# Routed experts: results and gates combined as fp16 high and low parts instead of float32

### Which function is being tuned?

```python
def _L2_ffn_ref(x, router_w, w1, b1, w2, b2):
    ...
    capacity = max(1, int(Sz * CAP_FACTOR / E) + 1)
    scores = jax.nn.softmax(jnp.einsum('bsd,ed->bse', x, router_w), axis=-1)
    scores_t = jnp.swapaxes(scores, 1, 2)
    gate_vals, sel_idx = jax.lax.top_k(scores_t, capacity)
    b_idx = jnp.arange(Bz)[:, None, None]
    tokens = x[b_idx, sel_idx]
    h = jnp.einsum('becd,edh->bech', tokens, w1) + b1[None, :, None, :]
    h = jax.nn.gelu(h, approximate=False)
    y = jnp.einsum('bech,ehd->becd', h, w2) + b2[None, :, None, :]
    gated = y * gate_vals[..., None]
    out = jnp.zeros_like(x).at[b_idx, sel_idx].add(gated)
    return out
...
x = x + jnp.tanh(g_ffn[2]) * _L2_ffn_ref(_layernorm(x, axis=-1), ...)
x = x + jnp.tanh(g_xattn[3]) * _L3_xattn_ref(_layernorm(x, axis=-1), ctx_1024, ...)
```

### What does the change do?

The turned results are kept as two fp16 parts: ScalarE writes the high part from PSUM, VectorE then subtracts it from the same PSUM bank and writes the low part. The turned gates are split likewise by GpSimd, chunk by chunk, after the experts' weights and ahead of the weights of the recurrent cell. The gates are scaled by 64 when they are picked, and the factor 1/64 goes into the layer's gate. TensorE takes three fp16 products (high-high and the two cross terms) where it took one float32 product. VectorE's order at the end is altered: low parts of entries stand ahead of each addition to `xT`, and the normalization's products come one chunk later.

```diff
--- before.py
+++ after.py
@@ -189,7 +189,7 @@
         F3 = sems("ffn3", "sel comp take best cand picked")
         X4 = sems("mlstm", "ctx_w peT_ps peT_act gate_ps absf lnf logf csum_ps aT_ps a cm "
                   "cmT_ps mld emx ones qblk qhalf khop_ps khop_act khop_dve cmblk qk d_ps d c h_ps h vin rs hn ht_ps y")
-        M5 = sems("moe5", "logit exp_in exp score scT_ps sel sel_ps ntok_ps ntok onehot gval xg_ps xg xg_lo gT_ps gT "
+        M5 = sems("moe5", "logit exp_in exp score scT_ps sel sel_ps ntok_ps ntok onehot gval xg_ps hi xg_lo gT_ps gT "
                   "ytok_ps ytok out_ps")
         X6 = sems("slot", "csq pn side_ps side sq sq_dve var rstd s_ps ein e attn "
                   "sum_ps rinv share rz_ps g_ps rz t n slots rest")
@@ -1916,11 +1916,20 @@
         h32_5 = small[:, 0:3 * EW].rearrange("p (s n) -> p s n", s=3)
         gval = work[:, B * SLOTS:2 * B * SLOTS].rearrange("p (b k) -> p b k", b=B)
         yT5 = work[:, B * SLOTS:2 * B * SLOTS].rearrange("p (b e k) -> p b e k", b=B, e=E)
-        ytok = work[0:SW, 2 * B * SLOTS:2 * B * SLOTS + 8 * ST * D].rearrange("p (b t d) -> p b t d", b=8, t=ST)
+        ytok = work[0:SW, 2 * B * SLOTS:2 * B * SLOTS + 8 * ST * D].bitcast(f16).rearrange("p (b r t d) -> p b r t d", b=8, r=2, t=ST)
         XG_END = 9 * D + 2 * F + E * EW
         xg = big[:, 9 * D + 2 * F:XG_END].bitcast(f16).rearrange("p (r e b k) -> p r e b k", r=2, e=E, b=B)
         W16_0, LO_0, PAIR_0 = E + FT, 2 * NT, 2 * NT
         gT = pe[0:SW, 2 * E * F:2 * E * F + B * ST * S].rearrange("p (b t s) -> p b t s", b=B, t=ST)
+        GW = BC * ST * S
+
+        def gates32(c):
+            return pe[0:SW, 2 * E * F + c * GW:2 * E * F + (c + 1) * GW]
+
+        def gates16(c):
+            at = gates32(c - 1) if c else vx[0:SW, 0:GW]
+            return at.bitcast(f16).rearrange("p (r k) -> p r k", r=2)
+
         GT_BANK = [(4, 6, 7)[b % 3] if b < 2 * BC else 6 + b % 2 for b in range(B)]
 
         def loaded5(e, j):
@@ -2036,6 +2045,12 @@
                     ins_ = pool.tensor_tensor(parts5(e, j)[:, 1, :], loaded5(e, j), parts5(e, j)[:, 0, :], SUB)
                 ins_.then_inc(M0["w16"], 1)
                 pool.wait_ge(M0["w16"], W16_0 + e + 1)
+            pool.wait_ge(M5["hi"], B)
+            pool.wait_ge(M5["gT"], B)
+            for c in range(NCH):
+                link(pool.tensor_copy(gates16(c)[:, 0, :], gates32(c)))
+                pool.tensor_tensor(gates16(c)[:, 1, :], gates32(c), gates16(c)[:, 0, :], SUB).then_inc(M0["w16"], 1)
+                pool.wait_ge(M0["w16"], W16_0 + E + c + 1)
             link(pool.tensor_scalar(gru_w[:, 3 * D:6 * D], gru_w[:, 3 * D:6 * D], W_UP, None, MUL))
             link(pool.tensor_copy(wh16[:, 0, :], gru_w[:, 3 * D:6 * D]))
             pool.tensor_tensor(wh16[:, 1, :], gru_w[:, 3 * D:6 * D], wh16[:, 0, :], SUB).then_inc(M0["w16"], 1)
@@ -2108,9 +2123,14 @@
                     te.wait_ge(M5["ytok"], b + 1)
                     if b == BC:
                         te.wait_ge(X6["side"], VG_0 + 3)
+                    if b % BC == 0:
+                        te.wait_ge(M0["w16"], W16_0 + E + b // BC + 1)
                     for j in range(ST):
-                        mm = te.matmul(bank(3 + b // BC)[:, (b % BC) * S:(b % BC + 1) * S], ytok[:, b % 8, j, :], gT[:, b, j, :],
-                                       start=(j == 0), stop=(j == ST - 1))
+                        at = ((b % BC) * ST + j) * S
+                        for n2, (p, q) in enumerate(PARTS):
+                            mm = te.matmul(bank(3 + b // BC)[:, (b % BC) * S:(b % BC + 1) * S], ytok[:, b % 8, p, j, :],
+                                           gates16(b // BC)[:, q, at:at + S], start=(j == 0 and n2 == 0),
+                                           stop=(j == ST - 1 and n2 == 2))
                     mm.then_inc(M5["out_ps"], 1)
                 if n >= 7 and n % BC == 3:
                     pe_cen(te, 6, (n - 7) // BC, bank(3 + (n - 7) // BC))
@@ -2173,8 +2193,7 @@
                 act.wait_ge(M5["ytok_ps"], b + 1)
                 if b >= 8:
                     act.wait_ge(M5["out_ps"], b - 7)
-                act.activation(ytok[:, b % 8, :, :], ps[0:SW, 512 * (b % 3):512 * (b % 3) + ST * D].rearrange(
-                    "p (t d) -> p t d", t=ST), ACT.Copy).then_inc(M5["ytok"], 1)
+                act.activation(ytok[:, b % 8, 0, :, :], results_ps(b), ACT.Copy).then_inc(M5["hi"], 1)
                 if b >= 8 and b % BC == 0:
                     act_square(act, 6, (b - 8) // BC, bank(3 + (b - 8) // BC))
                 if b >= 10 and b % BC == 2:
@@ -2185,10 +2204,18 @@
             act_update_w(act, 3, 4)
             act_rstd(act, link, 6, 3, bank(0))
 
+        def results_ps(b):
+            return ps[0:SW, 512 * (b % 3):512 * (b % 3) + ST * D].rearrange("p (t d) -> p t d", t=ST)
+
+        def dve_results_low(dve, b0, b1):
+            for b in range(b0, b1):
+                dve.wait_ge(M5["hi"], B + b + 1)
+                dve.tensor_tensor(ytok[:, b % 8, 1, :, :], results_ps(b), ytok[:, b % 8, 0, :, :], SUB).then_inc(M5["ytok"], 1)
+
         def act_high(act, c):
             for b in range(c * BC, (c + 1) * BC):
                 act.wait_ge(M5["xg_ps"], b + 1)
-                act.activation(xg[:, 0, :, b, :], bank(b % 4, SLOTS).rearrange("p (e k) -> p e k", e=E), ACT.Copy).then_inc(M5["xg"], 1)
+                act.activation(xg[:, 0, :, b, :], bank(b % 4, SLOTS).rearrange("p (e k) -> p e k", e=E), ACT.Copy).then_inc(M5["hi"], 1)
 
         def turned_gates(b):
             n = 512 * GT_BANK[b]
@@ -2228,7 +2255,7 @@
 
         def dve_low(dve, c):
             for b in range(c * BC, (c + 1) * BC):
-                dve.wait_ge(M5["xg"], b + 1)
+                dve.wait_ge(M5["hi"], b + 1)
                 dve.tensor_tensor(xg[:, 1, :, b, :], bank(b % 4, SLOTS).rearrange("p (e k) -> p e k", e=E), xg[:, 0, :, b, :],
                                   SUB).then_inc(M5["xg_lo"], 1)
 
@@ -2273,7 +2300,7 @@
             link(dve.tensor_scalar(run, src, -1.0, None, ALU.is_equal))
             link(dve.tensor_tensor_scan(first, run, zero, 0.0, ADD, MAX))
             link(dve.tensor_tensor(first, first, run, MUL))
-            dve.tensor_tensor(pick_b, run, scT, MUL).then_inc(M5["sel"], 1)
+            dve.scalar_tensor_tensor(pick_b, run, W_UP, scT, MUL, MUL).then_inc(M5["sel"], 1)
             dve.wait_ge(M5["sel_ps"], 1)
             dve_onehot(dve, 0)
             dve_onehot(dve, 1)
@@ -2309,16 +2336,19 @@
             link(dve.tensor_tensor(lnw6, wcols[:, COL_AT["gru_bi"][0]:COL_AT["gru_bi"][0] + 2],
                                    wcols[:, COL_AT["gru_bh"][0]:COL_AT["gru_bh"][0] + 2], ADD))
             link(dve.tensor_scalar(lnw6, lnw6, 0.5, None, MUL))
+            link(dve.tensor_scalar(up_g5, gt[:, 5:6], 1 / W_UP, None, MUL))
             link(dve.tensor_scalar(up_bh, col("gru_bh", 2), W_UP, None, MUL))
             loaded(dve, "later")
             dve.tensor_reduce(thr[:, 0:1], l3f_w[:, 0:F], AX, ADD, apply_absolute_value=True)
             dve.tensor_reduce(thr[:, 1:2], l3f_w[:, F:2 * F], AX, ADD, apply_absolute_value=True).then_inc(F7["thr"], 1)
             for c in range(NCH):
+                dve_results_low(dve, 4 * c + 2 if c else 0, min(4 * c + 6, B))
                 dve.wait_ge(M5["out_ps"], (c + 1) * BC)
-                dve.scalar_tensor_tensor(xT[:, cs(c)], bank(3 + c), gt[:, 5:6], xT[:, cs(c)], MUL, ADD).then_inc(s_x, 1)
-                if c:
-                    dve_normed(dve, 6, c - 1, bank(3 + c - 1))
-            dve_normed(dve, 6, NCH - 1, bank(3 + NCH - 1))
+                dve.scalar_tensor_tensor(xT[:, cs(c)], bank(3 + c), up_g5, xT[:, cs(c)], MUL, ADD).then_inc(s_x, 1)
+                if c >= 2:
+                    dve_normed(dve, 6, c - 2, bank(3 + c - 2))
+            for c in range(NCH - 2, NCH):
+                dve_normed(dve, 6, c, bank(3 + c))
 
 
 
@@ -2327,7 +2357,7 @@
 
         buf = [work[:, (2 + j) * T:(3 + j) * T] for j in range(4)]
         lnw6 = sm(2016, 2)
-        up_bh = sm(2018, 1)
+        up_bh, up_g5 = sm(2018, 1), sm(2019, 1)
         least = sm(1700, 2 * BC).rearrange("p (j b) -> p j b", j=2)
         total = sm(1708, 2 * BC).rearrange("p (j b) -> p j b", j=2)
         rc = sm(1716, NCH * BC).rearrange("p (c b) -> p c b", c=NCH)
@@ -2365,7 +2395,7 @@
                     te.wait_ge(X6["sq" if c % 2 == 0 else "sq_dve"], 2 * it + c // 2 + 1)
                     te.matmul(bank(c), mean_w, buf[0][:, cs(c)], start=True, stop=True).then_inc(X6["var"], 1)
                 if half == 0:
-                    te.wait_ge(M0["w16"], W16_0 + E + 1)
+                    te.wait_ge(M0["w16"], W16_0 + E + NCH + 1)
                     te.wait_ge(s_norm, NCH * 5)
                     pe_update_w(te, 4, len(VG_UNITS))
                 if half == 2 * ITERS:
```

### What did one profiled run look like?

One profiled execution on the slowest core, in us unless ns is written; L12 is line 12 of the kernel. 1 busy time (PEld: TensorE's weight loads), 2 busy tenths in 40 slices (PEclk: granted clock), 3 DMA queues, 4 the chain that ended last, 5 costly groups with the idle time before them and its releaser, 6 DMA issues.

```text
span 855.8 us, 13980 instructions
## 1 busy us (share of the span) xinstructions
PE 677.1 (79%) x5092; PEld 454.3 (53%) x5100; DVE 583.4 (68%) x1141; ACT 515.0 (60%) x1064; POOL 338.8 (40%) x365
## 2 busy tenths in 40 slices
PE   5559969148889994005899999999899999999987
PEld 5247837013345442003465795666568887777642
DVE  5669937348768771002699865888689823799988
ACT  5666623316667661002458747776588857889987
POOL 4776662742656667771002200000499701421100
PEclk8599969658999996556999999999799999999999
DMA  9326642110111111110220000002400000000001
GB/s 312 116 69 170 108 80 66 49 34 9 29 33 30 26 30 50 49 49 13 25 26 1 1 2 1 1 2 70 179 1 2 1 2 1 1 1 1 1 0 50
DMA packets 40274, 36.13 MB, mean 42 GB/s; under 512 B 21800, under 2 KB 30256, under 8 KB 40208
## 3 DMA queue, kind: packets, MB, share of 16 engines
q1 hardware_dynamic: 33616, 21.73, 8.7%
q0 software_dynamic: 6592, 13.51, 7.2%
HBM read 30.11 MB, written 5.11 MB: 41 GB/s over the span
## 4 chain that ended last, share of the span: by engine, by line
PE 52%; DVE 16%; another core or an unknown queue 15%; ACT 9%; issue 4%; DMA 2%; POOL 1%; SPq 0%; ACTq 0%; DVEq 0%; POOLq 0%
PE ps L1363 4%; PE ps L1028 3%; PE ps L1614 3%; PE ps L1651 3%; PE ps L1011 3%; PE ps L2134 3%; PE ps L2085 2%; PE ps L1642 2%; PE ps L213 2%; PE ps L1024 2%; PE ps L1040 2%; PE ps L1632 2%; PE ps L2425 2%; PE ps L1548 2%
## 5 line engine op out<-in xcount | busy, mean ns | idle before, releaser
L1529 POOL DMA_INDIRECT pe<-in_rpe,idx x128 | 123.9, 968 | 35.6 <-issue 31.1
L1011 PE MATMUL ps<-big 32*128 32x512 f16 x192 | 27.8, 386 | 62.1 <-DVE xT L1284 58.7
L1221 ACT ACTIVATE big<-ps 128x1024 f32<-128x1024 f32 x32 | 32.7, 1021 | 70.8 <-remote 40.3
L384 POOL DMA_INDIRECT pe<-normed_rows,pe x46 | 50.0, 1087 | 25.5 <-issue 9.2
L534 ACT ACTIVATE pe<-ps,wcols 128x256 f32<-128x256 f32 x92 | 37.6, 478 | 28.2 <-remote 11.7
L2019 POOL TENSOR_SCALAR big<-big,wcols 128x256 f32<-128x256 f32 x1 | 1.1, 1108 | 124.0 <-DMA big<-in_l3f_w 124.0
L1011 PEld LDWEIGHTS ps<-big 32*128 32x128 f16 x192 | 7.3, 93 | 77.1 <-issue 68.8
L435 PE MATMUL ps<-big 128*128 128x256 f16 x276 | 37.6, 282 | 11.7 <-DVE big L585 6.7
L1759 ACT ACTIVATE big<-ps,small 128x128 f32<-128x128 f32 x128 | 34.7, 383 | 17.5 <-PE ps L1642 17.5
L1363 PE MATMUL ps<-nT,big 128*128 128x512 f16 x192 | 44.4, 379 | 0.0
L1284 DVE SCALAR_TENSOR_TENSOR xT<-ps,gt,xT 128x128 f32<-128x128 f32 x16 | 5.6, 350 | 53.6 <-remote 51.4
(11 more groups left out here) (445 smaller groups left out, 2098.7 us busy)
## 6 DMA issues: line engine op xcount, KB each, us to landing
pe<-in_l2f_w SPq DMA_DIRECT2D x16, 256.0 KB
tile_results<-big SPq DMA_DIRECT2D x23, 128.0 KB
pe<-in_xrow SPq DMA_DIRECT2D x4, 512.0 KB, 3.7
big<-in_l0x_w SPq DMA_DIRECT2D x8, 256.0 KB
pe<-in_rpe,idx POOLq DMA_INDIRECT x128
cT<-in_cT SPq DMA_DIRECT2D x2, 512.0 KB, 4.5
nT<-in_l0x_w SPq DMA_DIRECT2D x4, 256.0 KB
vx<-in_l0x_w SPq DMA_DIRECT2D x4, 256.0 KB
```

The costliest lines, as they stand in the source:

```text
L384: pool.indirect_dma_start(out=xg16[:, i % RX, h, :, :].rearrange("p r n -> p (r n)"), out_offset=None, in_=xrows_d, in_offset=bass.Indirec ...
L1011: return te.matmul(bank(4 + t % 2), kT[quad(t), p, tok(b)], qblk1[quad(t), b % QS, r, :, :], start=(part == 0), stop=False)
L1221: act.activation(pr[:, b % 2, 2 * u:2 * u + 2, :, :].rearrange("p t j q -> p (t j q)"), ps[:, 2048:3072], ACT.Exp).then_inc(A2["exp"], 1)
L1529: pool.indirect_dma_start(out=pe[:, v * D:(v + 1) * D], out_offset=None, in_=ins["rpe"], in_offset=bass.IndirectOffsetOnAxis(ap=idx[:, v:v ...
```

### How fast was the old version?

| | |
|---|---|
| median of 3 runs | 856.38 us (856.0 to 856.62) |
| the profiled execution | 857.6 us, its span 855.8 us |
| busy share of the span | PE 79%, DVE 68%, ACT 60%, POOL 40% |
| float32 product of results and gates, L2112 | 96 matmul passes, 13.3 us busy in all, 690.0 to 709.1 us |
| float32 turn of the results, L2103 | 48 passes, 7.6 us busy |
| copy of the turned results, ACT L2176 | 16, 484 ns each |
| addition to `xT`, DVE L2318 | 4, 751 ns each; VectorE was idle for 10.5 us before them |
| granted TensorE clock from 689.9 to 718.0 us | 1.00 |

### Faster or slower?

New time over old: 1.0114, so slower.

The changed kernel takes 866.78 us (median of 8 runs) against 856.86 us for the kernel before in the same sessions (10 runs): a ratio of 1.0114, interval 1.0099 to 1.0129, so about 10 us slower. One of the eight runs took 1390.75 us and is left out of the ratio, as slow runs are throughout; without it the median is 866.58 us. The ratios and their intervals are reckoned from the runs of the same sessions and need not be the quotient of the two medians. The profiled execution took 864.24 us, its span 862.4 us.

The account below looks back on a forecast made before the run. TensorE was taken to bound the loop of results and gates. Terms of -2.1, +1.8, +0.3 and up to 0.8 us more were summed to about +0.3, giving 856.7 us, range 855.0 to 859.2.

Parts of the forecast that it names:

- The float32 products bind the loop and nine fp16 products cost 0.53 us instead of 0.67: Loop of results times gates: TensorE is the bound; nine fp16 products replace three float32 ones, saving 2.1 us over sixteen entries.
- The first product waits for VectorE's threshold sums and its low part, +1.8 us: Loop start, entry 0: VectorE is in its reductions until 691.02, so the first product starts about 691.85 instead of 690.04.
- GpSimd beside VectorE's last low parts costs 0.3 us: End of the experts: GpSimd's gate work slows the hidden layer's last low parts; last down-projection starts some 0.3 us late.
- The last gates are ready from 700 us, before they are needed: GpSimd's gate split: free at about 677.6, 5.6 us a chunk, the last ready from 700, before entry 12 needs it.
- The sum, about +0.3 us: Whole kernel: -2.1 for products, +1.8 for the first product, +0.3 and up to 0.8 more beside GpSimd.
- the open term of up to 0.8: End of the experts and loop start: an allowance of up to 0.8 us more, since the reductions may stretch beside GpSimd.
- The layer behind starts as before: After the loop: the following layer was claimed to start as before, with no time added or saved.
- The strongest way to the other side, 859.5 us: Reductions and low parts slow by half beside GpSimd, fourth chunk of gates late: 859.5 us; slower overall was given 0.25.

### Why was the prediction wrong?

The prediction was 856.7 us (range 855.0 to 859.2), no change; measured were 866.78 us against 856.86, a ratio of 1.0114.

**The main cause.** GpSimd's new gate instructions, each of 1536 columns, ran beside VectorE's last four subtractions of the hidden layer. Each of these, 0.71 us when undisturbed, did not end before the GpSimd instruction beside it, of 1.8 to 3.4 us, had ended: 10.64 us for the four, up to 3.59 us for one. The last down-projection (TensorE) stood still for 6.2 us behind them and then ran at a mean granted clock of 0.60, largely at the lower of its two levels (1.2 GHz), 4.74 us instead of 2.72: together 8.3 us of the 10.5 by which the changed kernel lost from the last expert on. With GpSimd's split put into the old kernel and nothing else changed, most of the loss was there (865.0 us against 857.36, ratio 1.0083; the four took 10.0 us); with the same work cut into pieces of 128 columns the four took 0.71 to 0.80 us each though GpSimd was as busy, and the kernel still took 863.12 us, since GpSimd then had the last gates ready too late; with GpSimd held back until they were done they took 0.71 us, and the kernel 861.52 us, as the tiny operations ahead of the loop now waited for GpSimd. The Trainium skill, "SBUF — State Buffer", section "Who interferes with whom", says that VectorE's second pair of SBUF ports is GpSimd's only pair, and that "it's an exclusive lock": a VectorE operation with both inputs in SBUF blocks for the whole of a GpSimd instruction that reads SBUF. The trace agrees for GpSimd's copies and subtractions: each of the four ends 0.6 us after one. Beside GpSimd's scaling of the experts' weights it differs: there such a subtraction took 1.11 us and ended 0.3 us before the scaling of 1.83 us.

The steps of the prediction, one by one:

- *The float32 products bind the loop and nine fp16 products cost 0.53 us instead of 0.67.* Right, and a little better: 0.50 us. In the loop of the changed kernel only 0.6 us of the 2.1 forecast were kept (18.9 us against 19.5), because about the first 5 us of it ran at a mean granted clock of about 0.66 after the gap. With the gap taken away (GpSimd's gates held back, the threshold sums in the loop, the tiny operations ahead of the experts) and the clock at 1.00 the loop took 17.3 us, 2.2 less than before.
- *The first product waits for VectorE's threshold sums and its low part, +1.8 us.* The mechanism was right, the size off: +2.6 us (3.9 us from the last results to the first product, 1.2 before). One tiny multiplication with both inputs in SBUF took 0.91 us beside GpSimd instead of 0.16. That the sums themselves hold the product back was shown by moving them behind the first two additions to `xT`, in the kernel with GpSimd held back: the first product came 1.2 us earlier.
- *GpSimd beside VectorE's last low parts costs 0.3 us.* This is the step that failed: it was 8.3 us. The trace for it was at hand. Low parts of 1.1 to 1.66 us beside GpSimd instructions of 512 columns had been read as a slowing by a half or so, to be carried over as a rate. Beside GpSimd's copies and subtractions they were waits for the end of one instruction (one of 1.66 us ended 0.57 us after the subtraction beside it), and so the new instruction's length (three times the columns, 3.1 to 3.4 us) was the number to carry over. The last of the experts has no slack for it either: four subtractions that each wait for an instruction of 1.8 or 3.4 us make the sum.
- *The last gates are ready from 700 us, before they are needed.* Right, with room to spare: they were ready at 694.24 us, and entry 12, the first of the last chunk, needed them at 712.5.
- *The sum, about +0.3 us.* Its three named terms, -2.1, +1.8 and +0.3, add to 0.0, and with the open term of up to 0.8 to at most 0.8; +0.3 lies between. That looseness does not matter beside the 8 us of the term for GpSimd.
- *The layer behind starts as before.* Right: the rest of the span is 146.4 us against 146.3.
- *The strongest way to the other side, 859.5 us.* It named the right pair of engines, but priced their meeting as a slowing by half, and put it on the sums as well as the low parts. Sums and the new low parts of the results were not disturbed: beside GpSimd a sum took 0.69 us and a low part read from PSUM 0.55 us, as when GpSimd was idle. The same page of the Trainium skill states both, that VectorE operations with at most one SBUF input outside its two-port modes do not contend, and that reductions on this chip never do; the trace agrees with these numbers.

**What the change is worth without the collision.** With GpSimd's gates held back until the low parts were written, the threshold sums moved into the loop and the tiny operations ahead of the experts, the kernel took 1.0006 of before (0.9982 to 1.0029; 846.03 us against 846.73 on another chip). So the collision and the things that stand ahead of the loop account for the loss. By the chain of waits this kernel gains 1.7 us from the last expert on and loses 0.8 ahead of it, where the tiny operations now stand; whether the 0.9 us between are really gained stays open.

### What carries over to other kernels?

When work goes to GpSimd, list what VectorE does with both operands in SBUF during that time, and price each such operation on the chain at the full length of the GpSimd copy or subtraction that may be running, not at a rate. Long GpSimd instructions are cheap for GpSimd and dear for a waiting VectorE, short ones the reverse (4.6 against 7.6 us for a chunk here); better than either is a place where VectorE reads PSUM or has nothing due. An idle time of TensorE of 6 us is paid again in clock behind it, here with 2.0 us in the down-projection alone.

### What did the runs show of the hardware that was not expected?

- A VectorE `tensor_scalar` on two columns, with a single tensor input in SBUF, lasted 2.95 us beside a GpSimd subtraction of 3.08 us and ended with it, while the next but one, on a single column, took 0.15 us beside a GpSimd copy of 1.46 us. A small VectorE operation is not safe by being small; why the one waited and the other did not, no run here separates.
- It goes the other way too, but mildly: GpSimd's copy of 1536 columns took 1.82 us beside the waiting subtractions and 1.46 us without them.
- What GpSimd runs matters, not only how long: beside its `tensor_scalar` of 1.83 us a subtraction of VectorE took 1.11 us and ended first, beside its subtraction of 1.62 us the same took 1.66 us and ended 0.57 us after it.
- Cutting a GpSimd instruction of 1536 columns into twelve raised a copy from 1.46 to 2.91 us and a subtraction from 3.10 to 4.66 us, an extra 0.13 to 0.14 us for each added instruction.
